# Row-by-row transfers from SP and ScalarE for 25 of the 832 gathered tiles of each sum pass of a graph network

## The chip, the cores and the metric

The kernel runs on one core of a Trainium2 chip. The metric is the time of one execution on the device in microseconds (us); the core's span in the trace is nearly the same. One program does all the work: four graph layers, one after the other, with a barrier of all engines between the parts.

## What is computed

The reference is a stack of four graph layers on 6250 nodes with 128 features and 106250 edges. The edges are sorted by their destination. Cut to what matters here, with `x` the node features:

```
edge_index = stack([src, dst])
x = layernorm(x + L0(x, edge_index, ...))             # sigmoid attention, segment_sum over dst
x = layernorm(x + L1(x, edge_index, ...))             # softmax attention over 4 heads
x = layernorm(x + L2(x, edge_index, ...))             # below
x = layernorm(x + L3(x, edge_index, edge_type, ...))  # below, two relation layers

# L2 ("gin"):  sum_hu = segment_sum(x[src], dst)
#              z = (1 + eta) * x + sum_hu, then two matmuls, relu, layernorm
# L3 ("rel1", "rel2"), twice:
#              xw  = einsum('nc,rco->rno', h, W)      # 8 relations
#              agg = segment_sum(xw[edge_type, src], dst)
```

The three sums over edges of L2 and L3, each a row gather followed by a segment sum, are the three **sum passes**. All three have the same form: for each edge, read one row of 128 float32 (512 bytes) out of a table in device memory, and add it to the row of the edge's destination.

## The kernel before

**Tiles and items.** The edge list is cut into tiles of 128 edges. There are 831 of them, filled up to 832, which is 208 units of four (`UNIT`). The destination nodes are cut into 49 blocks of 128. A tile whose edges end in two blocks is worked on twice, once for each block; such a piece of work is an **item**, and item number = tile number + number of block changes so far, at most 48. There are 880 items, 220 units of four.

**A sum pass** (`sum_items`, L883) runs these engines side by side:

- GpSimd (POOL) issues one indirect DMA for each tile (`gather_tiles`, L708, the DMA at L719). Each brings 128 rows, one into each partition, into a place of the ring `K.ring`. The ring has 64 places, so unit v reuses the places of unit v - 16. Ahead of the first DMA of unit v the issuing queue waits on `summed`, until all items of unit v - 16 are summed: its last item is (v - 16) * 4 + 3 + 48.
- SP (`tell_landed`, L724) waits for the four DMAs of each unit in turn and then adds one to `landed` (L729). It does nothing else in the pass.
- TensorE (PE) reads the four places of a unit of items out of `K.numbers` (`tile_slots`, L732), waits for `landed` (`after_landed`), and multiplies each tile with a 0/1 matrix `K.member`, which sums its rows by destination (L922).
- VectorE (DVE) makes the 0/1 matrix (`member`, L752) and adds the four results of a unit to `K.acc` (L878).
- ScalarE (ACT) has nothing to do.

**Building the numbers.** `build_graph` (L353) runs once, early. VectorE works out, among others, the block and the ring place of each item (`K.numbers`, L442 to L450), and takes six turned lists out of PSUM as TensorE produces them, one after the other (L477, L481). SP and ScalarE meanwhile load the node features (L383).

Only the order in which the code is written sets what each engine does next. There is no scheduler.

## Times and profile before

| | us |
|---|---|
| median of three runs | 6523.32 |
| lowest, highest | 6523.26, 6528.59 |
| the profiled execution | 6525.71 |
| its span in the trace | 6523.8 |
| sum pass gin, within the span | 2970 to 4020 |
| sum pass rel1, within the span | 4199 to 5235 |
| sum pass rel2, within the span | 5395 to 6435 |

The three sum passes are 48% of the span. The rest (attention pass 116 to 1270, softmax pass, and the passes over nodes) is not touched, apart from a few instructions in `build_graph`. In the rows further down, an engine's name with a q (SPq, POOLq) is its instruction queue, and "idle before <-releaser" is the time in which the engine stood still before the instruction, and what ended it.

### The profile page before, as it was taken

What the parts mean: (1) busy time and instruction counts of PE and PEld (TensorE: products, weight loads), DVE (VectorE), ACT (ScalarE), POOL (GpSimd) and SP (SyncE); (2) the same over time, 40 slices, a digit from 0 to 9 for tenths busy, and PEclk for the clock granted to TensorE, in tenths of its full rate; (3) what the DMA queues carried; (4) which work ended last, traced back from release to release, by engine and by line L of the source; (5) the groups of instructions that cost most, each with busy time, mean ns of one, the idle gap of its engine ahead of it and who ended that gap; (6) DMA issues with size and microseconds to landing.
All of it is one profiled execution on the core that took longest, in us unless ns stands there. A gap on an engine that the chain in (4) does not pass through costs nothing. (4 is left out here: it accounts for less than half of the span.)

```text
span 6523.8 us, 96974 instructions
## 1 busy us (share of the span) xinstructions
PE 3252.5 (50%) x16357; PEld 2655.8 (41%) x16358; DVE 3384.0 (52%) x10614; ACT 1022.8 (16%) x4116; POOL 4258.7 (65%) x4707
## 2 busy tenths in 40 slices
PE   4666666694444444403444446744444484444441
PEld 4555555543444444402333334433333343333331
DVE  5666666665666666674333335733333343333334
ACT  1111111133444444410000001400000020000000
POOL 3777777436766666536777775477777707777773
PEclk9777777755666656655555556855555585555555
DMA  2111111101211111111111112311111141111111
GB/s 56 49 48 48 48 48 48 31 17 45 56 50 49 50 49 49 40 34 47 52 53 52 53 53 67 135 53 53 52 53 53 52 162 54 53 53 52 53 53 41
DMA packets 210936, 352.96 MB, mean 54 GB/s; under 512 B 99057, under 2 KB 130820, under 8 KB 210692
## 3 DMA queue, kind: packets, MB, share of 16 engines
q0 software_dynamic: 134656, 279.65, 15.4%
q1 hardware_dynamic: 72332, 69.45, 3.1%
q10 hardware_dynamic: 3704, 1.63, 0.1%
q14 instruction: 216, 1.77, 0.1%
q8 instruction: 28, 0.46, 0.0%
HBM read 289.23 MB, written 61.20 MB: 54 GB/s over the span
## 5 line engine op out<-in xcount | busy, mean ns | idle before, releaser
L922 PE MATMUL bank<-ring,member 128*128 x5280 | 1355.2, 438 | 1977.0 <-SPq L729 1402.3
L878 DVE TENSOR_TENSOR acc<-acc,bank 128x128 f32 x3520 | 1005.0, 286 | 2036.2 <-PE bank L922 1617.0
L922 PEld LDWEIGHTS bank<-ring,member 128*128 128x128 f32 x5280 | 1166.1, 325 | 2165.7 <-issue 2165.7
L719 POOL DMA_INDIRECT ring<-rel_table,rel_tile x1664 | 1571.5, 944 | 667.3 <-issue 503.1
L1012 POOL DMA_INDIRECT ring<-soft_table,row_numbers x880 | 852.3, 969 | 391.0 <-issue 265.6
L719 POOL DMA_INDIRECT ring<-in_x,src_tile x832 | 844.4, 1015 | 290.5 <-issue 266.6
L719 POOL DMA_INDIRECT ring<-gin_table,src_tile x832 | 786.4, 945 | 258.3 <-issue 251.4
L1140 PE MATMUL bank<-ring,member 128*128 128x132 f32 x1760 | 426.4, 417 | 613.2 <-ACT member L1078 477.0
L1140 PEld LDWEIGHTS bank<-ring,member 128*128 128x128 f32 x1760 | 375.3, 311 | 633.6 <-issue 535.2
L752 DVE TENSOR_TENSOR member<-col,node 128x512 f32<-128x512 f32 x660 | 455.0, 690 | 39.7 <-issue 39.5
L849 PE MATMUL bank<-own,attn_member_t 128*128 x1760 | 364.8, 372 | 59.6 <-issue 53.8
L858 PE MATMUL bank<-ring,attn_gated 128*128 x1760 | 350.4, 365 | 7.0 <-DVE attn_gated L825 5.8
L849 PEld LDWEIGHTS bank<-own,attn_member_t 128*128 128x128 f32 x1760 | 310.0, 265 | 104.4 <-issue 104.4
L858 PEld LDWEIGHTS bank<-ring,attn_gated 128*128 128x128 f32 x1760 | 327.7, 278 | 19.7 <-issue 13.0
L813 DVE TENSOR_TENSOR attn_product<-bank,ring 128x128 f32<-128x128 f32 x880 | 194.6, 283 | 233.3 <-SPq L729 179.1
L1267 DVE TENSOR_TENSOR acc<-acc,bank 128x132 f32 x880 | 255.6, 290 | 106.9 <-issue 5.2
L841 PE MATMUL bank<-ident_b,attn_member_b 128*128 128x128 bf16 x880 | 104.0, 252 | 354.5 <-DVE attn_member_b L752 354.5
L1532 POOL TENSOR_TENSOR ring<-ring,affine 128x128 f32<-128x128 f32 x147 | 66.7, 453 | 282.4 <-DVE ring L1483 238.4
L841 PEld LDWEIGHTS bank<-ident_b,attn_member_b 128*128 128x128 bf16 x880 | 58.5, 109 | 404.4 <-DVE attn_member_b L752 273.9
L794 ACT ACTIVATE attn_gate<-attn_logit 128x4 f32<-128x4 f32 x220 | 45.2, 205 | 1021.3 <-DVE attn_logit L820 1021.3
L1368 ACT ACTIVATE rel_nodes_root<-rel_nodes_moments,eps 128x1 f32<-128x1 f32 x49 | 14.4, 295 | 1124.7 <-DVE rel_nodes_moments L1363 1124.7
L1603 ACT COPY rel_nodes_x_t<-bank 128x128 f32<-128x128 f32 x49 | 13.0, 265 | 1109.9 <-PE bank L1654 1109.9
(264 smaller groups left out, 4371.0 us busy)
## 6 DMA issues: line engine op xcount, KB each, us to landing
ring<-rel_table,rel_tile POOLq DMA_INDIRECT x1664, 2.5
rel_table<-gin_nodes_rows SPq DMA_DIRECT2D x49, 512.0 KB, 2.6
rel_table<-rel_nodes_rows SPq DMA_DIRECT2D x49, 512.0 KB, 2.6
ring<-soft_table,row_numbers POOLq DMA_INDIRECT x880
ring<-in_x,src_tile POOLq DMA_INDIRECT x832, 2.5
ring<-gin_table,src_tile POOLq DMA_INDIRECT x832, 2.5
soft_table<-attn_nodes_rows SPq DMA_DIRECT2D x49, 68.0 KB, 1.6
ring<-soft_table SPq DMA_DIRECT2D x49, 64.0 KB, 2.0
```

Of the source, the lines that this page charges most:

```text
L719: pool.indirect_dma_start(out=K.ring[:, at % TILE_RING, 0:D], out_offset=None, in_=table, in_offset=bass.IndirectOffsetOnAxis(ap=index[:, ...
L752: return nc.vector.tensor_tensor(K.member[:, u.s % RING, :, :] if out is None else out, bcast(K.col[:, :], 1, UNIT), K.node[:, bass.ds(u.a ...
L813: last = nc.vector.tensor_tensor(product[:, k, :], bank_q[u.s % 2][:, k * P:(k + 1) * P], at_slot(K, slot[k], D), ALU.mult)
L841: last = nc.tensor.transpose(turned_view(u)[:, k, :], member_b[:, u.s, k, :], K.ident_b[:, :])
L849: last = nc.tensor.matmul(bank_q[u.s % 2][:, k * P:(k + 1) * P], member_t[:, u.s % 2, k, :], at_block(K.own, b[k], D), start=True, stop=True)
L858: last = nc.tensor.matmul(bank_s[u.s % 2][:, k * P:(k + 1) * P], gated[:, u.s % 2, k, :], at_slot(K, slot[k], D), start=True, stop=True)
L878: nc.vector.tensor_tensor(into, into, banks[u.s % 2][:, k * P:(k + 1) * P], ALU.add).then_inc(added, 1)
L922: last = nc.tensor.matmul(banks[u.s % 2][:, k * P:(k + 1) * P], K.member[:, u.s, k, :], at_slot(K, slot[k], D), start=True, stop=True)
L1012: pool.indirect_dma_start(out=K.ring[:, u.s * CHUNK + k, 0:ROW1], out_offset=None, in_=table, in_offset=bass.IndirectOffsetOnAxis(ap=index ...
L1140: last = nc.tensor.matmul(sum_of(j, k), K.member[:, j, k, :], K.ring[:, u.s * CHUNK + j * UNIT + k, 0:W], start=True, stop=True)
L1267: nc.vector.tensor_tensor(into, into, sum_of(j, k), ALU.add).then_inc(added, 1)
L1532: nc.gpsimd.tensor_tensor(o, norm[:, u.s, :], affine[1][:, :], ALU.add).then_inc(j, 1)
```

## The change

In each of the three sum passes POOL no longer gathers the tiles 32, 64, ..., 800, which are 25 tiles. Each of them is brought as 128 transfers of one row of 512 bytes. The row number is loaded into a register, eight numbers by one load (`BURST`), and the transfer's address is taken from that register. SP brings the 12 tiles 64, 128, ..., 768, eight rows after each unit that it tells as landed. ScalarE brings the 13 tiles 32, 96, ..., 800, each in one go. The tiles whose number divides by 32 get four ring places of their own (64 to 67), which they use in turn. Tile 0 goes into the first of them and is still gathered by POOL.

For this, `build_graph` writes two edge lists (row numbers of the tables) to device memory, and each sum pass first loads one of them (448 KB) as `list_by_row`, out of which SP and ScalarE read. VectorE corrects the places in `K.numbers` (`by_hand`).

```diff
+BY_ROW, ROW_SLOTS, BURST = 32, 4, 8
@@ build_graph, sync
             load_nodes(sp, 0, NB // 2)
+            sp.dma_start(row_lists[0].rearrange("p (g c) -> p g c", c=P), src_rows[:, :, :]).then_inc(lists_kept, 16)
+            sp.wait_ge(rel_ready, 1)
+            sp.dma_start(row_lists[1], rel_i[:, :]).then_inc(lists_kept, 16)
+            sp.wait_ge(lists_kept, 2 * 16)
@@ build_graph, vector
+            nc.vector.tensor_copy(rel_i[:, :], rel_f.rearrange("p g c -> p (g c)")).then_inc(rel_ready, 1)
+            def by_hand():   # three tensor_scalar, two scalar_tensor_tensor, one tensor_tensor, each on one row of 880
...
             for a in range(len(arrays)):
+                if a == 1:
+                    by_hand()
@@ gather_tiles
         for k in range(UNIT):
             at = v * UNIT + k
+            if by_row and at % BY_ROW == 0 and at:
+                continue
+            slot = row_slot(at) if at % BY_ROW == 0 else at % TILE_RING
@@ new
+    def after_free(self, eng, T):
+        if T >= BY_ROW * (ROW_SLOTS + 1):
+            eng.wait_ge(self.summed, (T - BY_ROW * ROW_SLOTS + self.g.blocks - 1) // UNIT + 1)
+    def bring(self, eng, engine, T, first):
+        q, r = T // P, T % P
+        numbers = self.nc.values_load_multi_w_load_instructions(
+            self.list[r:r + 1, q, first:first + BURST], engines=(engine,), ...)[1]
+        for j in range(BURST):
+            eng.dma_start(self.K.ring[first + j:first + j + 1, row_slot(T), 0:D],
+                          self.table[bass.ds(numbers[j], 1), :]).then_inc(self.rows_in[T // BY_ROW % ROW_SLOTS], 16)
+    def after_landed(self, eng, T):
+        m = T // BY_ROW
+        eng.wait_ge(self.rows_in[m % ROW_SLOTS], 16 * P * (m // ROW_SLOTS + (m % ROW_SLOTS > 0)))
@@ sum_items, sync
-            tell_landed(sp, g, gathered, landed)
+            sp.dma_start(list_by_row[:, :, :], ...).then_inc(list_in, 16)
+            sp.wait_ge(list_in, 16)
+            arrived, slots = [0] * (TILE_RING // UNIT), TILE_RING // UNIT
+            for v in range(g.tile_units):
+                T, n = v * UNIT, v % slots
+                by_row = v and T % BY_ROW == 0
+                arrived[n] += 16 * (UNIT - 1 if by_row else UNIT)
+                sp.wait_ge(gathered[n], arrived[n])
+                if by_row:
+                    rows.after_landed(sp, T)
+                sp.sem_inc(landed, 1)
+                coming = (v // slots + 1) * TILE_RING
+                if coming < tiles:
+                    if n == 0:
+                        rows.after_free(sp, coming)
+                    rows.bring(sp, mybir.EngineType.SP, coming, n * BURST)
@@ sum_items, scalar
+            act.wait_ge(list_in, 16)
+            for T in range(BY_ROW, tiles, 2 * BY_ROW):
+                rows.after_free(act, T)
+                for n in range(P // BURST):
+                    rows.bring(act, mybir.EngineType.Activation, T, n * BURST)
```

GpSimd's queue in the gin pass before has one run of 832 gathers:

```order
L894 UNCONDITIONAL_BRANCH
L719 DMA ring<-gin_table,src_tile 128x128 x832
L885 UNCONDITIONAL_BRANCH
L1790 ISA
L1523 UNCONDITIONAL_BRANCH
```

The same place in the changed kernel:

```order
L960 UNCONDITIONAL_BRANCH
L754 DMA ring<-gin_table,src_tile 128x128 x807
L947 UNCONDITIONAL_BRANCH
L1880 ISA
L1612 UNCONDITIONAL_BRANCH
```

25 gathers have left GpSimd's queue. SP's queue at the gin pass before, where the waits for landed units issue nothing that is listed; L898 is the pass, L1697 and L1693 belong to the node passes on either side:

```order
L1697 DMA gin_table<-x_nodes 128x128 x7
L1308 UNCONDITIONAL_BRANCH
L898 UNCONDITIONAL_BRANCH
L885 UNCONDITIONAL_BRANCH
L1684 UNCONDITIONAL_BRANCH
L1693 DMA rel_table<-gin_nodes_rows 128x1024 x10
```

The start of SP's gin pass in the changed kernel. TENSOR_LOAD reads eight row numbers into registers; each ISA row is the register move of the one-row DMA behind it:

```order
L964 UNCONDITIONAL_BRANCH
L966 DMA gin_list_by_row<-row_list 128x896
L781 TENSOR_LOAD gin_list_by_row
L785 ISA
L785 DMA ring<-gin_table 1x128
L785 ISA
L785 DMA ring<-gin_table 1x128
L785 ISA
L785 DMA ring<-gin_table 1x128
```

Here 192 such bursts of one load, eight moves and eight DMAs came in, one between each two `landed` steps of the first 192 units. ScalarE's queue, empty in the pass before, has 208 bursts of the same kind. In `build_graph`, VectorE's rows after the first list taken from PSUM are, in the changed kernel:

```order
L504 SCALAR_TENSOR_TENSOR node<-own,bank 128x432
L482 TENSOR_SCALAR member<-acc 1x880
L483 TENSOR_SCALAR acc<-acc 1x880
L485 TENSOR_SCALAR acc<-acc 1x880
L487 SCALAR_TENSOR_TENSOR acc<-acc,numbers 1x880
L489 SCALAR_TENSOR_TENSOR member<-member,acc 1x880
L491 ISA numbers<-numbers,member 1x1760
L508 CAST src_row<-bank 128x448
```

Before, the `src_row` cast followed the `node` row at once; six instructions stand between them now.

## Rows read from the trace of the kernel before

**Rows 1.** Stretches of two sum passes: start:end, length, busy time of each engine

```profile
core 0: us, PE busy (x) PEld busy (x) DVE busy (x) ACT busy (x) POOL busy (x), PEclk, DMA share, GB/s
2970.00:4012.00 1042.00, 450.32 (x1752) 387.60 (x1752) 396.29 (x1097) 0.00 (x0) 786.36 (x832) 0.51 0.18 52
4199.00:5230.00 1031.00, 446.34 (x1736) 384.01 (x1736) 393.23 (x1088) 0.00 (x0) 778.79 (x825) 0.50 0.18 53
```

**Rows 2.** Waits in the rel1 pass, 4199 to 5230: total us, times, longest

```profile
PE bank L922 <- SPq L729: 480.4, 165, 3.8
```

**Rows 3.** The gathers' line L719: duration ns min/median/max, first and last start

```profile
L719 POOL DMA_INDIRECT ring<-rel_table,rel_tile x1664: 940/944/1431, 4199.9 to 6424.8; - x185
L719 POOL DMA_INDIRECT ring<-gin_table,src_tile x832: 940/944/1348, 2971.2 to 4009.9; - x167
```

**Rows 4.** Issues of SP's queue at the start, timeline: start us, duration us

```profile
10.65 0.23 SPq L540 DMA_DIRECT2D b<-in_L_gnn_gat_bias  x1
10.92 0.25 SPq L540 DMA_DIRECT2D fold_skip_b<-in_L_gnn_skip_b  x1
11.21 0.68 SPq L540 DMA_DIRECT2D gin_b<-in_L_gnn_b  x2
```

**Rows 5.** Line L383, whose transfers have a register in their address: whole run

```profile
L383 SPq MOVE x_nodes<-in_x x24: 29/29/29, 40.3 to 59.1; - x24
L383 SPq DMA_DIRECT2D x_nodes<-in_x x24: 347/347/411, 40.4 to 59.2; - x24
```

**Rows 6.** Line L383 in 40.3 to 42 alone, SP's and ScalarE's queue together

```profile
L383 SPq DMA_DIRECT2D x_nodes<-in_x x2: 392/402/411, 40.4 to 41.3; - x2
L383 ACTq DMA_DIRECT2D x_nodes<-in_x x2: 385/399/413, 40.4 to 41.2; - x2
```

**Rows 7.** Line L195, a load into a register on SP's queue

```profile
L195 SPq TENSOR_LOAD <-order_unsorted x1: 469/469/469, 38.1 to 38.1; - x1
```

**Rows 8.** DMA issues of the page: KB each, median us from issue to landing

```profile
rel_table<-gin_nodes_rows SPq DMA_DIRECT2D x49, 512.0 KB, 2.6
gin_table<-x_nodes SPq DMA_DIRECT2D x49, 64.0 KB, 1.6
```

**Rows 9.** Timeline of the start of the rel1 pass, POOL and PE

```profile
4199.86 0.96 POOL L719 DMA_INDIRECT ring<-rel_table,rel_tile  x1 [12.98 <-ACTq L885]
4206.94 2.07 PE L922 MATMUL bank<-ring,member 128*128 x8 [12.54 <-DVE member L752]
4266.78 2.07 PE L922 MATMUL bank<-ring,member 128*128 x8 [2.82 <-SPq L729]
4268.95 0.95 POOL L719 DMA_INDIRECT ring<-rel_table,rel_tile  x1 [0.30 <-PE bank L922]
4286.73 2.07 PE L922 MATMUL bank<-ring,member 128*128 x8 [2.86 <-SPq L729]
4289.05 2.07 PE L922 MATMUL bank<-ring,member 128*128 x8 [0.25 <-issue]
4291.69 2.07 PE L922 MATMUL bank<-ring,member 128*128 x8 [0.57 <-DVE acc L878]
```

**Rows 10.** Timeline of the end of the gin pass and the next part's start

```profile
4009.89 0.94 POOL L719 DMA_INDIRECT ring<-gin_table,src_tile  x1 [0.30 <-issue]
4016.07 1.58 DVE L878 TENSOR_TENSOR acc<-acc,bank 128x128 f32 x4 [4.57 <-PE bank L922]
4020.56 0.88 DVE L1411 SCALAR_TENSOR_TENSOR gin_nodes_z_in<-x_nodes,eta,acc 128x128 f32<-128x128 f32 x3 [2.92 <-PEq L1791]
```

**Rows 11.** Timeline of VectorE in the building of the numbers

```profile
55.90 1.07 DVE L445 TENSOR_TENSOR acc<-own 128x896 f32<-128x896 f32 x1
58.29 0.61 DVE L448 TENSOR_SCALAR numbers<-acc 1x880 int32<-1x880 int32 x1
67.64 1.14 DVE L477 SCALAR_TENSOR_TENSOR node<-own,bank 128x448 f32<-128x448 f32 x2 [2.26 <-PE bank L512]
70.99 1.14 DVE L481 CAST src_row<-bank 128x448 int32<-128x448 f32 x2 [2.21 <-PE bank L512]
74.34 1.14 DVE L481 COPY ends<-bank 128x448 f32<-128x448 f32 x2 [2.21 <-PE bank L512]
```

**Rows 12.** DMA queues of the page: packets, MB, share of 16 engines over the span

```profile
q0 software_dynamic: 134656, 279.65, 15.4%
q1 hardware_dynamic: 72332, 69.45, 3.1%
```

More of the change, by code:

```diff
@@ L705, in at_block, with row_slot, gather_tiles @@
     return t[:, bass.ds(b, 1), start:start + n].rearrange("p a d -> p (a d)")
-def gather_tiles(nc, pool, K, g, table, index, gathered, summed, opened):
+def row_slot(T):
+    return TILE_RING + T // BY_ROW % ROW_SLOTS
+def gather_tiles(nc, pool, K, g, table, index, gathered, summed, opened, by_row=False):
     slots = TILE_RING // UNIT
@@ L729, in tell_landed, with __init__ @@
         sp.sem_inc(landed, 1)
+class ByRow:
+    def __init__(self, nc, g, K, table, list_by_row, rows_in, summed):
+        self.nc, self.g, self.K, self.table, self.list, self.rows_in, self.summed = nc, g, K, table, list_by_row, rows_in, summed
+    def after_free(self, eng, T):
[4 more added lines that the diff above has]
+        numbers = self.nc.values_load_multi_w_load_instructions(
+            self.list[r:r + 1, q, first:first + BURST], engines=(engine,), min_val=0, max_val=self.table.shape[0] - 1,
+            skip_runtime_bounds_check_because="edges name nodes of the graph")[1]
+        for j in range(BURST):
[4 more added lines that the diff above has]
+        eng.wait_ge(self.rows_in[m % ROW_SLOTS], 16 * P * (m // ROW_SLOTS + (m % ROW_SLOTS > 0)))
 def tile_slots(nc, engine, K, u):
     return nc.values_load_multi_w_load_instructions(
-        K.numbers[SLOT_NO:SLOT_NO + 1, bass.ds(u.at(UNIT), UNIT)], engines=(engine,), min_val=0, max_val=TILE_RING - 1,
+        K.numbers[SLOT_NO:SLOT_NO + 1, bass.ds(u.at(UNIT), UNIT)], engines=(engine,), min_val=0, max_val=TILE_RING + ROW_SLOTS - 1,
         skip_runtime_bounds_check_because="tiles are numbered within the ring")[1]
@@ L880, in add_sums, with sum_items @@
     return add
-def sum_items(nc, g, K, name, table, index):
+def sum_items(nc, g, K, name, table, index, row_list):
     with ExitStack() as ctx:
@@ L891, in sum_items @@
         opened = M.sem("opened")
+        list_by_row = M.sb("list_by_row", [P, g.groups, P], I32)
+        list_in, rows_in = M.sem("list_in"), [M.sem(f"rows_in{b}") for b in range(ROW_SLOTS)]
+        rows = ByRow(nc, g, K, table, list_by_row, rows_in, summed)
+        tiles = g.tile_units * UNIT
         block = ctx.enter_context(nc.Block())
@@ L895, in _ @@
         def _(pool):
-            gather_tiles(nc, pool, K, g, table, index, gathered, summed, opened)
+            gather_tiles(nc, pool, K, g, table, index, gathered, summed, opened, by_row=True)
         @block.sync
         def _(sp):
-            tell_landed(sp, g, gathered, landed)
+            sp.dma_start(list_by_row[:, :, :], row_list.rearrange("p (g c) -> p g c", c=P)).then_inc(list_in, 16)
+            sp.wait_ge(list_in, 16)
[13 more added lines that the diff above has]
+                    rows.bring(sp, mybir.EngineType.SP, coming, n * BURST)
+        @block.scalar
+        def _(act):
+            act.wait_ge(list_in, 16)
[3 more added lines that the diff above has]
+                    rows.bring(act, mybir.EngineType.Activation, T, n * BURST)
         @block.vector
@@ L1767, in gnn @@
         records = nc.dram_tensor("records", (g.groups * P * P, 3), I32).ap()
+        row_lists = [nc.dram_tensor(f"row_list{j}", (P, g.groups * P), I32).ap() for j in range(2)]
         gin_table = nc.dram_tensor("gin_table", (rows, D), F32).ap()
```

29 lines of the change are left out of this document (22 added, 7 removed).

## The prediction

> **What bounds the kernel now.** I first read the stretches of the sum passes [rows 1]. In 1042 us of the gin pass TensorE is busy for 450, VectorE for 396 and ScalarE for nothing, and the DMA engines are at 18%. GpSimd shows 786 us, but its column leaves out the time between two gathers. So I take its pace from the line of the gathers [rows 3]: 832 starts from 2971.2 to 4009.9 are 1038.7 / 831 = 1.250 us from one to the next, for a duration of 0.944. The remaining 0.30 is there before each one, so a gather costs 1.25 us and GpSimd never rests. The waits agree: in the rel1 pass TensorE waits 480 us for SP's `landed` step, 165 times, at most 3.8 us [rows 2], and SP only passes on that gathers have landed. A unit of four tiles comes every 5.0 us. TensorE and VectorE need 2.3 to 2.6 us for one when it is there already: the unit at 4289.05 starts 2.32 after that at 4286.73, the next 2.64 later [rows 9]. The end of the pass follows the last gather: it starts at 4009.89, the last adds at 4016.07, and the next part at 4020.56 [rows 10]. So each gather taken off GpSimd is worth 1.25 us of the pass, as long as the 25 tiles get there in time by another way.
>
> **What goes.** 25 x 1.25 = 31.2 us in each pass, 93.7 us in three. The last tiles (801 to 831) are all gathered as before, so the tail stays.
>
> **What one row costs its queue.** It is a register move and a one-row DMA. The move is 0.029 us [rows 5]. For the DMA the nearest rows by shape are two loads of one partition on SP, 0.23 and 0.25 us, with about 0.04 between one end and the next start (10.65 + 0.23 to 10.92, 10.92 + 0.25 to 11.21) [rows 4]. These have no register in their address. The loads that have one are of 128 partitions: 0.347 us [rows 5], and 0.385 to 0.413 in the first two pairs, where SP and ScalarE issue at the same time [rows 6]. That is 0.05 more. Lower bound: 0.029 + 0.04 + 0.23 + 0.04 = 0.34. Upper bound: 0.029 + 0.04 + 0.41 + 0.04 = 0.52. I take the one-partition rows, since that is the shape, plus the 0.05 for two queues at once: 0.24 + 0.05 + 0.11 = **0.40 us a row**. A load into a register is 0.469 us and a gap, 0.51 [rows 7]; no row shows one of eight values, so I take it for the same. A burst is then 0.51 + 8 x 0.40 = 3.71 us, from 3.23 to 4.67 with the bounds.
>
> **Does it fit?** SP has one burst for each unit; a unit now takes 807 x 1.25 / 208 = 4.85 us on average. It fits, at the upper bound too (4.67 and about 0.1 for the waits). ScalarE has 16 bursts for a tile, 59.4 us (51.7 to 74.7). It owes one in 64 tiles, which GpSimd passes in 62 x 1.25 = 77.5 us. It fits as well. SP's `landed` step stands behind the burst of the unit before, and TensorE waits for that step; with 3.71 in 4.85 it is back in time in the steady state.
>
> **The start of the pass.** This is where the new waits are. ScalarE can start only when the list is in: an issue of 0.4 and the 2.6 us of a 512 KB transfer [rows 8], together 3.0 us; TensorE's first unit comes 7.1 us after the first gather anyway (4206.94 - 4199.86) [rows 9], so that load hides from SP. Tile 32 is then complete at 3.0 + 59.4 + 2.0 (a 64 KB landing is 1.6 [rows 8], and a little) = 64.4 us. Its unit, number 8, would be there at about 7.1 + 8 x 5.0 - 1.25 = 46. So TensorE stands for some 18 us. That by itself costs nothing; it costs only what GpSimd then waits. GpSimd's next condition is for unit 16: last item 3 + 48 = 51, thirteen units summed. Before, the thirteenth unit starts at 4266.78 and ends at 4268.85, and GpSimd's row at 4268.95 names it as releaser [rows 9]. Tile 64 itself runs at 4199.86 + 80, so there are some 11 us in hand. Now SP tells unit 8 at 64.4 and unit 12 four bursts later, each 3.71 + 0.1: 79.6. TensorE is through at 79.6 + 2.2 = 81.8. GpSimd is done with its 63 gathers before tile 65 at 63 x 1.25 = 78.8. It loses **3.0 us**, once in each pass, 9 us in all. After that SP gains over a unit in each unit time, and every further tile of ScalarE has a head start. With 0.34 us a row the sums are 56.7, 69.9, 72.1 and nothing is lost; with 0.52 they are 79.7, 98.8, 101.0 and 22 us are lost in each pass. Each 0.01 us more a row costs 160 rows' worth, 1.6 us a pass, once the 11 us are used up.
>
> **Building the numbers.** The cast of the list (0.63) falls into VectorE's 2.26 us wait before 67.64 [rows 11]. `by_hand` is three operations of 0.61 and three of about 1.07 [rows 11], near 5.3 us with its waits. It starts at 68.8 and ends at 74.1, in place of a wait of 2.21 us. The list `src_row` is then taken at 74.1 to 75.2 rather than to 72.1, and TensorE, which needs that bank for the array after next, waits from about 74.3. That makes 1 us. The wait of 2.21 us that hides the rest comes with each array. SP's two list stores end near 70, long before the part does.
>
> **The DMA engines.** 3200 rows a pass are at most two packets each. 72332 packets of the hardware queues took 3.1% of 16 engines' 6523.8 us, 0.045 each [rows 12]. Even if all the rows fell on one engine that is 288 us of about 1010, beside its 18% [rows 1]. It would be at 47%. I take it for nothing.
>
> A rule speaks against the change. Rows first: the DMA engines are at 18% [rows 1] while the gathers' issue fills the pass [rows 3], so here the issue is what is short. The Trainium skill, DMA: Bandwidth & Descriptors, section Issuing engines are not separate DMA queues, says that DMAs of several engines share the same 16 DMA engines, and that starting them from several saves only sequencer time, "which is usually small relative to the DMA itself". By that the sum would be 0 and the time 6523; by the rows it is the 1.25 us each. I go by the rows, since the saving it calls small is the whole pass here.
>
> **The sum.** 93.7 - 9.0 - 1.0 = 83.7 us. The profiled execution (6525.7, span 6523.8) goes to 6442.0; it lies 2.4 above the median, so against the median of 6523.3 it is **6439.6, say 6440**. From 0 to 22 us lost a pass it is 6431 to 6498.
>
> **Rivals.**
>
> First, a row costs near the upper bound, 0.52. For it: the only rows with a register in the address and both queues busy show 0.41 for the DMA [rows 6]. Against it: they have 128 partitions, and one-partition ones are 0.23 [rows 4]. Stall 22.2 a pass: 6523.3 - 93.7 + 66.6 + 1 = 6497.
>
> Second, the one that ends slower: the two queues shut each other out while a DMA is issued, so that the rows of SP and ScalarE take turns. Place: ScalarE's tile, 16 x (0.51 + 8c). It decides from where that passes 77.5 us, c = 0.54. If a DMA of 0.25 must wait for one of the other queue's, the row is 0.11 + 2 x 0.25 = 0.61, say 0.60: 85 us a tile, 13 tiles 1105, and 5 us for the list and landing, then the last eight units at 2.5 each: TensorE ends at 1130 where it now ends at 4016 - 2971 = 1045. That is 85 us more a pass, 6523 + 255 + 1 = 6779. Against it: the first pairs at once cost 0.05 more, not 0.35 [rows 5, 6]. For it: after the first pairs the two queues hardly meet, with 24 in 19 us each, so no row shows both at full pace.
>
> The Trainium skill, Perfetto Trace Analysis, section DMA Instruction — HWDGE (DVE, Sync), has this as a rule: the block that generates descriptors is shared by the issuing sequencers and locked while it works. By that rule the time would be the 6779 above if the lock covers the whole issue; rows 6 bear out only a part of it.
>
> Third, GpSimd's own pace suffers from 9600 small transfers beside it. 3% on its 1.25 us would be 30 us a pass and eat everything: 6523. For it there is no row; gathers of three passes all run at 1.25 with nothing beside them, so it is untried. Against it: DMA at 18%.
>
> That the change does not do what it says is shut out: the queue has 807 gathers in the place of 832.
>
> **How the numbers follow.** Forecast 0.65 (6428 to about 6475), first rival 0.17 (to 6503), second 0.11, third 0.05, and 0.02 below. The range goes from the end without a stall, a little under 6431, to just above the first rival: 6428 to 6502. A measurement of this kernel can tell about 0.2%, 13 us, from no change. Faster by more than that: 0.65 + 0.02 + 0.15 of the first rival's 0.17 = 0.82. Within: its other 0.02 and 0.04 of the third rival = 0.06. Slower: the second rival's 0.11 and the last 0.01 of the third = 0.12.
>
> **What would show it.** GpSimd's gathers in a pass start 806 steps of 1.25 us apart, but for one gap of 0 to 6 us near tile 65. SP's and ScalarE's row DMAs take 0.27 to 0.31 us, a burst 3.7, a ScalarE tile 59. TensorE has one wait of about 18 us near 45 us into the pass and then runs at SP's burst pace, about 3.8 us a unit, for ten units or so. It is wrong if row DMAs are over 0.4 us, if ScalarE's tiles follow each other without a rest, or if the gathers' pace leaves 1.25.

## Result, and the profile after

| | us |
|---|---|
| changed kernel, median of five runs (lowest, highest) | 6490.92 (6490.22, 6494.99) |
| kernel before, the runs beside it, median of five | 6528.24 (6523.26, 6530.76) |
| ratio, 95% interval | 0.9947 (0.9932 to 0.9961) |
| profiled execution of the changed kernel | 6494.99 |

The change makes the kernel faster, by 0.53%, some 35 us (37 between the two medians, 30.6 between the two spans in the traces). The forecast was 84 us. The sign and the range held, but more than half of the gain is missing. Two steps of the forecast failed: the time that GpSimd loses before tile 65 was put at 9 us in three passes and is 34.3, and the steps between gathers, put at an unchanged 1.25 us, lose another 29.1.

The page of the changed kernel, its span and its queues:

```profile
span 6493.2 us, 126912 instructions
q0 software_dynamic: 132256, 274.73, 15.2%
q1 hardware_dynamic: 82268, 74.12, 3.3%
q10 hardware_dynamic: 13688, 4.21, 0.3%
```

and the third of these queues before the change:

```profile
q10 hardware_dynamic: 3704, 1.63, 0.1%
```

The span is 30.6 us shorter. Against [rows 12] the indirect queue has 2400 packets less, and two other queues have some 20000 more, yet their share of the DMA engines is only 3.6%.

Now the stretches of the gin and rel1 passes, in the columns of [rows 1]:

```profile
core 0: us, PE busy (x) PEld busy (x) DVE busy (x) ACT busy (x) POOL busy (x), PEclk, DMA share, GB/s
2974.00:4006.00 1032.00, 447.67 (x1752) 385.14 (x1752) 396.32 (x1097) 0.00 (x0) 772.72 (x807) 0.51 0.19 54
4192.00:5222.00 1030.00, 449.96 (x1752) 387.22 (x1752) 396.43 (x1097) 0.00 (x0) 770.82 (x807) 0.51 0.19 54
```

TensorE and VectorE do the same work as before and the DMA share is 0.19 instead of 0.18. GpSimd has 25 gathers less in each pass. But 807 gathers at 1.25 us would take 1007.5 us from first to last start. The line of the gathers, which answers to [rows 3], shows that they took longer:

```profile
L754 POOL DMA_INDIRECT ring<-rel_table,rel_tile x1614: 938/944/1461, 4191.8 to 6395.2; - x180
L754 POOL DMA_INDIRECT ring<-gin_table,src_tile x807: 938/944/1456, 2973.7 to 4003.4; - x162
...
  PE bank L1011: 111.7, 254
```

From 2973.7 to 4003.4 are 1029.7 us, 22 us too many. The last row says that GpSimd waited 111.7 us for TensorE's sums, in 254 waits (before, the same view shows 5.2 us in 17). Most of these are the usual 0.30 us ahead of a gather, now put down to TensorE: 254 x 0.30 = 76. The other 35.5 us are three long waits, one in each pass. I took the distance from each gather to the next out of the same records. The excess over 1.25 us a gather falls into two kinds:

| pass | first to last start | one gap, before tile 65 | the rest, in single gathers |
|---|---|---|---|
| gin | 1029.8 | 11.5 | 10.8 (42 of them over 1.3 us) |
| rel1 | 1027.3 | 11.2 | 8.6 |
| rel2 | 1028.8 | 11.6 | 9.7 |
| sum | | 34.3 | 29.1 |

That closes the account: -93.7 + 34.3 + 29.1 = -30.3 for the three passes. The steps before the change were together 1.5 us shorter than 1.25 each, so it is -28.8. The gin pass starts 2.5 us later (2973.7 instead of 2971.2), and the time from each pass's last gather to the next pass, or to the end, is together 4.2 us shorter. That is -30.5, against -30.6 in the span. Of the 2.5 us, the building of the numbers costs 1.05: from the `node` row to the list `starts` it was 67.64 to 77.69 and is 68.65 to 79.75, and in the experiments with the same building code it is 11.1 us too. The rest comes and goes: with that same code the first attention gather starts between 116.0 and 118.0 and the gin pass between 2968.5 and 2975.8.

**The gap.** The waits in 2973 to 4012 are where it shows first (total us, times, longest):

```profile
PE bank L1011 <- SPq L976: 428.9, 139, 26.7
POOL ring L754 <- PE bank L1011: 35.9, 80, 11.8
```

In [rows 2] the longest wait for SP was 3.8 us. Now one is 26.7, and GpSimd has one of 11.8. The timeline places both: first TensorE's, for unit 8 (with tile 32) and unit 12, and then GpSimd's.

```profile
2980.76 2.07 PE L1011 MATMUL bank<-ring,member 128*128 x8 [195.25 <-DVE member L814]
...
3044.57 2.07 PE L1011 MATMUL bank<-ring,member 128*128 x8 [26.72 <-SPq L976]
3048.67 2.07 PE L1011 MATMUL bank<-ring,member 128*128 x8 [2.02 <-DVE acc L940]
...
3061.39 2.07 PE L1011 MATMUL bank<-ring,member 128*128 x8 [2.40 <-DVE member L814]
```

```profile
3051.54 0.94 POOL L754 DMA_INDIRECT ring<-gin_table,src_tile  x1 [0.30 <-issue]
3064.27 0.94 POOL L754 DMA_INDIRECT ring<-gin_table,src_tile  x1 [11.79 <-PE bank L1011]
```

This is the place and the order that the prediction described: tile 32 comes late, unit 12 is summed late, GpSimd stands before tile 65. Only the size is another: 11.5 us instead of 3.0.

**Single gathers.** In the middle of the pass, timeline of GpSimd and VectorE:

```profile
3154.03 0.95 POOL L754 DMA_INDIRECT ring<-gin_table,src_tile  x1 [0.30 <-issue]
3155.13 0.69 DVE L814 TENSOR_TENSOR member<-col,node 128x512 f32<-128x512 f32 x1
3155.28 1.35 POOL L754 DMA_INDIRECT ring<-gin_table,src_tile  x1 [0.30 <-issue]
3156.95 0.94 POOL L754 DMA_INDIRECT ring<-gin_table,src_tile  x1 [0.31 <-issue]
```

The gather at 3155.28 starts on time, lasts 1.35 instead of 0.94 us, and the next is late by as much. It started while VectorE's `member` operation ran, which had 0.54 us left. Over the three passes the delay goes with this one thing (medians, us):

| `member` starts so long after a gather's start | left of it when the next gather starts | gathers | delay |
|---|---|---|---|
| 0.60 | 0.04 | 71 | 0 |
| 0.70 | 0.14 | 46 | 0.01 (up to 0.07) |
| 0.80 | 0.24 | 25 | 0.12 |
| 0.90 | 0.34 | 15 | 0.22 |
| 1.02 | 0.46 | 31 | 0.33 |
| 1.12 | 0.56 | 17 | 0.43 |
| 1.20 | 0.63 | 13 | 0.50 |
| 1.23, just ahead of the next gather | 0.72 | 7 | 0 |

So the gather is late by what is left of `member` less some 0.12 us, at most by 0.515 here. A `member` that starts under 0.04 us ahead of the gather does nothing. Of the 708 gathers that start while an add of VectorE runs (L940, one operand in PSUM), none is late by more than 0.02 us. Three more gathers, one a pass right behind the gap, wait 0.21 to 0.38 us for TensorE. Before, `member` ran as often, but at a harmless place. Timeline of before in the rel1 pass:

```profile
4505.51 0.69 DVE L752 TENSOR_TENSOR member<-col,node 128x512 f32<-128x512 f32 x1 [0.22 <-issue]
4506.11 0.94 POOL L719 DMA_INDIRECT ring<-rel_table,rel_tile  x1 [0.30 <-issue]
4507.36 0.94 POOL L719 DMA_INDIRECT ring<-rel_table,rel_tile  x1 [0.30 <-issue]
```

It ends 0.09 us after the gather's start, and the next one is on time. Four gathers a unit at 1.25 us kept this place, unit after unit.

**The price of a row.** The moves and DMAs of line L785 in the changed kernel:

```profile
L785 ACTq MOVE ring<-gin_table x1664: 29/29/29, 2976.4 to 3898.4; - x185
L785 ACTq DMA_DIRECT2D ring<-gin_table x1664: 228/229/536, 2976.5 to 3898.4; - x185
L785 SPq DMA_DIRECT2D ring<-gin_table x1536: 224/225/324, 2980.9 to 3932.3; - x192
L785 ACTq FUSED_REGOPS  x4992: 37/37/43, 2976.4 to 6289.5; - x200
```

and the loads of eight numbers in front of them, line L781 of the same kernel:

```profile
L781 ACTq TENSOR_LOAD <-gin_list_by_row x208: 547/828/967, 2975.8 to 3894.2; - x104
L781 SPq TENSOR_LOAD <-gin_list_by_row x192: 683/688/879, 2980.0 to 3928.5; - x192
```

A row comes every 0.385 us on ScalarE and every 0.408 on SP, where the prediction had 0.40. A load of eight is 0.83 and 0.69 us, not 0.47. On ScalarE the first DMA behind a load takes 0.46 too, so that from one burst to the next it is 4.17 us (SP, where it has no time to wait: 4.11) and the load's part of it 4.17 - 8 x 0.385 = 1.09. A ScalarE tile takes 67.4 to 68.1 us from its first load to the end of its last DMA.

### The profile page after: what moved, and what is told of

It reads as the page before. It is cut to its first block and busy times, and to the rows that moved or that the text cites. A ratio compares the mean times of both kernels' runs of the same rounds, so it can differ in the third digit from the quotient of the medians.

```text
span 6493.2 us, 126912 instructions
## 1 busy us (share of the span) xinstructions
PE 3250.7 (50%) x16357; PEld 2654.2 (41%) x16358; DVE 3390.0 (52%) x10621; ACT 1023.8 (16%) x4116; POOL 4215.0 (65%) x4632
## 5 line engine op out<-in xcount | busy, mean ns | idle before, releaser
L940 DVE TENSOR_TENSOR acc<-acc,bank 128x128 f32 x3520 | 1004.9, 285 | 2006.8 <-PE bank L1011 1552.6
L754 POOL DMA_INDIRECT ring<-rel_table,rel_tile x1614 | 1543.2, 956 | 674.2 <-issue 438.9
L754 POOL DMA_INDIRECT ring<-gin_table,src_tile x807 | 773.0, 958 | 262.8 <-issue 221.8
L1152 ACT COPY peak<-soft_node_u 128x4 f32 x880 | 170.0, 193 | 105.7 <-ACT peak L1152 13.8
```

The lines of the kernel that those rows point to most:

```text
L754: pool.indirect_dma_start(out=K.ring[:, slot, 0:D], out_offset=None, in_=table, in_offset=bass.IndirectOffsetOnAxis(ap=index[:, at:at + 1] ...
L940: nc.vector.tensor_tensor(into, into, banks[u.s % 2][:, k * P:(k + 1) * P], ALU.add).then_inc(added, 1)
L1152: nc.scalar.copy(K.peak[:, bass.ds(registers[0][k], 1), :].rearrange("p a h -> p (a h)"), node_u[:, u.s % 2, k, TOPMOST, :]).then_inc(peak ...
```

## The experiments

Four theories go by letters in the expectations. **A**: the gap before tile 65 comes from tile 32, whose ScalarE transfers end too late, and from nothing else. **C**: a single slow gather is one that starts while VectorE's two-input `member` runs. **D**: the small transfers themselves slow the gathers, which is the third rival of the prediction. **E**: `member` gets to that place because SP's burst, 4.11 us, is longer than the three gathers of a unit with a hand-brought tile, 3.75 us, so that SP tells this unit late. (B and F are spelled out in the expectation that has them.) In the changed kernel 2.87 and 2.99 us pass from the last gather of a unit to SP's step where the unit's number leaves 0 or 1 when divided by 8, and 2.49 in the others; before it was 2.47 for all. These are medians of the gin pass, up to the start of the step's record; single steps come up to 3.9 us behind in every kernel, before too.

The length of that record shows a second wait, which E leaves out. SP's step of unit 48 and of unit 56:

```profile
L976 SPq EVENT_SEMAPHORE  x1: 1309/1309/1309, 3229.4 to 3229.4; - x1
L976 SPq EVENT_SEMAPHORE  x1: 28/28/28, 3268.8 to 3268.8; - x1
```

In each unit that divides by 16 the missing tile is SP's own, and the step stands 1.1 to 1.5 us until the rows of SP's last burst have landed. The median end of the step is there 4.20 us behind the unit's last gather and in the unit after it 3.36; where only the burst's length counts (8, 24, 40, ...) it is 2.87, then 2.52. Of the 29.1 us of excess some 8 fall in the first 32 units, while SP catches up, some 15 in the eight units from each that divides by 16 on, and some 6 in the other eights.

The time of before beside e1 to e4 was 6527.86 us, beside e6 to e9 6529.38, and beside e10 and e11 6522.13 (medians). Excess means: over 1.25 us a gather, for gin, rel1 and rel2, without the gap.

### Tile 32 gathered by GpSimd

```diff
-            if by_row and at % BY_ROW == 0 and at:
+            if by_row and at % BY_ROW == 0 and at > BY_ROW:
-                by_row = v and T % BY_ROW == 0
+                by_row = T > BY_ROW and T % BY_ROW == 0
-            for T in range(BY_ROW, tiles, 2 * BY_ROW):
+            for T in range(3 * BY_ROW, tiles, 2 * BY_ROW):
```

> The changed kernel, but tile 32 of each sum pass is gathered by GpSimd again, so 24 tiles come by rows and ScalarE begins with tile 96. Theory A (the gap of 11.4 us in GpSimd's gathers at tile 65 of each pass comes from tile 32, which ScalarE completes 71 us into the pass): the gap goes, one gather of 1.25 us comes back, 3 x (11.4 - 1.25) = 30 us less than the changed kernel, near 6460 us. Theory B (the gap comes from SP's slower landed steps, or moves on to ScalarE's next tile, 96): a gap of 5 us or more stays somewhere in the pass, and the time stays near 6490.

Measured: 6457.25 us, ratio 0.9895 (0.9878 to 0.9911). No pass has a gap, and the excess is 12.4, 5.9 and 6.7 us. The changed kernel is 34 us slower than this one, and its three gaps were 34.3, and of what is left, 4.1 us less excess and 3.8 more for one more gather in each pass cancel out. A holds: without tile 32 on ScalarE there is no gap. The slow gathers are a second matter, since most of them stay.

### No `member` operation

A memset of one column stands in its place; the sums are not the reference's.

```diff
-                member(nc, K, u).then_inc(member_ready, 1)
+                nc.vector.memset(K.member[:, u.s, 0, 0:1], 0.0).then_inc(member_ready, 1)
```

> The changed kernel, but in the sum passes VectorE's 0.69 us operation that makes the 0/1 matrix is left out (a one-column memset stands in its place), so the sums are not the reference's. Theory C (a gather that is due while this operation runs starts late, by what is left of it; some 10 us a pass beyond the gap): the gathers' excess over 1.25 us outside the gap falls from about 10 us to under 2 in each pass; 25 to 30 us less than the changed kernel, near 6463. Theory D (the 3200 one-row transfers of a pass slow the gathers beside them): the 10 us stay, and the time is within 6 us of the changed kernel's 6491.

Measured: 6468.03 us, ratio 0.9909 (0.9892 to 0.9925). The gaps stay, 11.8, 12.4 and 12.4 us. The excess goes to 1.2, 1.1 and 1.1, with one step over 1.3 us. The gathers' line of this kernel:

```profile
L754 POOL DMA_INDIRECT ring<-gin_table,src_tile x807: 941/947/985, 2969.9 to 3990.5; - x162
```

The longest gather is 0.985 us, where the changed kernel has 1.456, with all 3200 row transfers of a pass still there. C holds, and D falls. The gain on the changed kernel is 23 us, a little under the expected 25 to 30, as the gaps grew by some 2.

### All tiles gathered, the rows brought beside them

GpSimd gathers all 832 tiles; SP and ScalarE bring their 25 into four places that nobody reads, and SP waits for a tile's rows 32 tiles later.

```diff
-            gather_tiles(nc, pool, K, g, table, index, gathered, summed, opened, by_row=True)
+            gather_tiles(nc, pool, K, g, table, index, gathered, summed, opened)
-            eng.dma_start(self.K.ring[first + j:first + j + 1, row_slot(T), 0:D],
+            eng.dma_start(self.K.ring[first + j:first + j + 1, row_slot(T) + ROW_SLOTS, 0:D],
-                if by_row:
-                    rows.after_landed(sp, T)
+                if T > BY_ROW and T % BY_ROW == 0:
+                    rows.after_landed(sp, T - BY_ROW)
```

> GpSimd gathers all 832 tiles as before; SP and ScalarE bring the same 3200 rows a pass as in the changed kernel, but into four further places that nobody reads, and SP waits for a tile's rows 32 tiles later. So all the row traffic is there, and the phase of the units is as before. Theory C (VectorE's operation, not the rows): the gathers keep 1.25 us with under 2 us of excess a pass; the time is that of the kernel before plus the 2 us of the number building, 6525 to 6530. Theory D (row traffic): an excess of about 10 us a pass, near 6558.

Measured: 6533.74 us, ratio 1.0008 (0.9999 to 1.0018). The gathers' line:

```profile
L754 POOL DMA_INDIRECT ring<-gin_table,src_tile x832: 941/947/1442, 2973.3 to 4015.3; - x167
```

The whole cost of the transfers, loads and SP's bursts, without the saving, is 6 us, within what can be told from nothing. The time was expected at 6525 to 6530 and the excess under 2 us a pass; it is 3.3, 3.2 and 2.0 us, a miss. Some 5 of these 8.5 us are 18 gathers that started under `member`; the rest is a step of 1.252 us in the median where it was 1.249, and the kernel below in which no row is brought has 1.251. So D has little left. It also fits E: units of four gathers last 5.0 us, longer than SP's burst, and SP is in time (2.5 us in the median, in the units that divide by 8 or 16 too).

### Neither gathered nor brought

GpSimd leaves out the 25 tiles and nobody brings them.

```diff
-                if by_row:
-                    rows.after_landed(sp, T)
                 sp.sem_inc(landed, 1)
-                coming = (v // slots + 1) * TILE_RING
-                if coming < tiles:
-                    if n == 0:
-                        rows.after_free(sp, coming)
-                    rows.bring(sp, mybir.EngineType.SP, coming, n * BURST)
...
-            for T in range(BY_ROW, tiles, 2 * BY_ROW):
-                rows.after_free(act, T)
-                for n in range(P // BURST):
-                    rows.bring(act, mybir.EngineType.Activation, T, n * BURST)
```

> The changed kernel, but nobody brings the 24 + 1 tiles (the places keep old contents, so the sums are not the reference's); the list loads and GpSimd's 807 gathers stay. It is what the change could give at best. Theories A and C: no gap at tile 65, and the phase between gathers and VectorE still shifts at every 32nd tile, so some excess stays, 2 to 8 us a pass: 6525 - 94 + 6 to 24 = 6437 to 6455. Theory D: the rows were the cause, so no excess at all, under 1 us a pass: near 6431.

Measured: 6433.17 us, ratio 0.9854 (0.9837 to 0.987). The passes are 1009.1, 1008.4 and 1008.5 us from first to last gather, and the excess is 1.6, 0.9 and 1.0. This is the floor for the change: 94.7 us less than before, against the 93.7 of 75 x 1.25. My expectation of 2 to 8 us of excess in a pass was wrong. I had thought that units of three gathers would bring `member` to the bad place by themselves. They don't: SP's step follows the last gather by 2.48 us in the median here, whatever the unit. It takes SP's burst too, and this is what E was formed on. Taken alone, so small an excess is what D expected; it is the run without `member` that speaks against D.

### `member` in four pieces

On top of the first experiment, the operation of 128 x 512 becomes four of 128 x 128.

```diff
-                member(nc, K, u).then_inc(member_ready, 1)
+                for k in range(UNIT):
+                    last = nc.vector.tensor_tensor(K.member[:, u.s, k, :], K.col[:, :],
+                                                   K.node[:, bass.ds(u.at(UNIT, k), 1)].broadcast_to([P, P]), ALU.is_equal)
+                last.then_inc(member_ready, 1)
```

> The kernel with tile 32 gathered by GpSimd, and VectorE's operation that makes the 0/1 matrix of a unit cut into four, one for each tile, some 0.25 us each in place of 0.69. SP's bursts stay as in the changed kernel. Theory C with a lock for one operation's length: a gather that is due waits at most 0.25 us in place of 0.5, so the excess falls to less than half, 1 to 5 us a pass; 6440 to 6452. If instead the gather waits until VectorE is idle: the four operations follow each other without a gap, last some 1.0 us, and the excess stays or grows, 6455 to 6470.

Measured: 6447.37 us, ratio 0.9873 (0.9856 to 0.9889). The excess is 3.5, 4.4 and 4.6 us, together 12.5 instead of 25.0. The groups of lines in 3150 to 3900 show VectorE's pieces of 286 ns beside the gathers' mean:

```profile
L754 POOL DMA_INDIRECT ring<-gin_table,src_tile x599 | 568.4, 949 | 182.7 <-issue 165.9 <-PE bank L1014 16.8
...
L998 DVE TENSOR_TENSOR member<-col,node 128x128 f32<-128x128 f32 x656 | 147.5, 286 | 8.9 <-issue 8.9
```

The longest gather is 1.112 us instead of 1.456. A gather now loses at most the rest of one piece. VectorE works longer (4 x 0.286 = 1.14 against 0.69) and the pass is still faster, so it is the length of one operation that costs GpSimd, not the work. C holds.

### ScalarE loads 16 numbers at a time

The changed kernel, with ScalarE's bursts doubled; SP keeps eight.

```diff
-                for n in range(P // BURST):
-                    rows.bring(act, mybir.EngineType.Activation, T, n * BURST)
+                for n in range(P // 16):
+                    rows.bring(act, mybir.EngineType.Activation, T, n * 16, 16)
```

> The changed kernel (tile 32 by ScalarE), but ScalarE reads sixteen row numbers with one load in place of eight. In the changed kernel's trace a burst of eight takes ScalarE 4.17 us, of which eight rows at 0.385 are 3.08 and the load with the first transfer behind it 1.09 us. Theory F (that 1.09 is paid for each load, not for each number): a tile takes 8 x 1.09 + 128 x 0.385 = 58 to 60 us in place of 66.7, tile 32 is complete 7 us earlier and the gap in GpSimd's gathers falls from 11.4 us to 4 to 5; about 20 us less than the changed kernel, near 6470. Rival (it grows with the count of numbers): the tile stays near 66 us and the time near 6491.

Measured: 6478.08 us, ratio 0.9921 (0.9904 to 0.9937). The gaps are 7.5, 6.3 and 6.3 us instead of 11.5, 11.2 and 11.6. The time was expected near 6470. ScalarE's loads, and the gather behind the gap:

```profile
L781 ACTq TENSOR_LOAD <-rel_list_by_row x208: 1186/1300/1499, 4188.2 to 6263.2; - x104
```

```profile
3058.06 0.94 POOL L754 DMA_INDIRECT ring<-gin_table,src_tile  x1 [7.83 <-PE bank L1011]
```

A load of 16 is 1.30 us, one of eight 0.83. So a load is some 0.36 us and 0.06 for each number, neither of one price nor wholly by number. A tile takes 62.5 to 63.2 us instead of 67.4 to 68.1; I had expected 58 to 60, and a gap of 4 to 5. The direction is that of A: some 5 us less on the tile take 4.0 to 5.3 off the gap. The size shows that a load has a price by the number too, and this is what the prediction lacked.

### SP without a burst ahead of a three-gather unit, first try

To test E, tile 32 goes to GpSimd and SP's 128 rows are spread over bursts of 9 and 10, with none after the units whose successor has only three gathers.

```diff
-                    rows.bring(sp, mybir.EngineType.SP, coming, n * BURST)
+                    sizes = [9, 9, 10, 9, 9, 9, 9, 0] * 2
+                    if sizes[n]:
+                        rows.bring(sp, mybir.EngineType.SP, coming, sum(sizes[:n]), sizes[n])
```

> The kernel with tile 32 gathered by GpSimd, and SP's 128 rows of a tile put into 14 of its 16 units: bursts of 9 or 10 rows, and none after the units 7 and 15 of each 16, behind which a unit of three gathers comes 3.75 us later. Theory E (the remaining slow gathers come because a burst of 4.1 us holds SP's landed step back behind the unit of three gathers, and VectorE's operation then falls on a gather's start): the lag from a unit's last gather to its landed step is 2.5 us everywhere, the excess of the gathers falls from 6 to 12 us to under 3 us a pass; 10 to 25 us less than the kernel with tile 32 on GpSimd, 6432 to 6447. Rival (the shift of phase at the three-gather units is enough by itself, or ScalarE's transfers are behind it): the excess stays, near 6457.

Measured: 6492.43 us, ratio 0.9945 (0.9928 to 0.9961), and an excess of 21.8, 17.6 and 14.7 us. A miss. The loads tell why:

```profile
L781 SPq TENSOR_LOAD <-gin_list_by_row x168: 904/2052/2394, 2979.1 to 3950.4; - x168
```

The median load takes 2.05 us, one of eight 0.69. It is not the ninth number that costs this. By their place in the burst's tile, the loads of nine that start at number 0, 28, 64 or 92 take 0.91 to 0.94 us, the other loads of nine, which start at 9, 37, 46, 55, 73, 101, 110 or 119, 2.05, and those of ten, from 18 and 82, 2.26 (medians of 36 loads each). So a load is dear when its start doesn't divide by four; all loads of eight and of 16 start at multiples of eight. This is read from the trace; no run moved the start alone. A burst comes only every 5.9 us, more than a unit's 5.0, and SP's step is 16 to 20 us behind the unit's last gather in the median of each pass. This doesn't test E as it was meant. It does show that an SP which is late makes more slow gathers, not fewer.

The same with `member` in four pieces:

> Tile 32 by GpSimd, SP's bursts of 9 and 10 rows with none ahead of a three-gather unit, and the 0/1 matrix made in four operations: the three changes together. If theories A, C and E hold, each pass is its 808 gathers at 1.25 us and nothing else: 6525 + 2 - 90 = 6437 less some microseconds of shorter ends of the passes, 6430 to 6440, equal to the kernel with even bursts alone within 5 us. If the split costs TensorE or VectorE more than it saves, it is slower than that by 5 us or more.

Measured: 6490.8 us, ratio 0.994 (0.9923 to 0.9956). The excess falls to 5.3, 5.5 and 6.1 us, as C has it, but the time stays. GpSimd is faster, but SP is not, and its step is now 23 to 24 us behind. It holds TensorE and with it the end of each pass: from the last gather of gin to the first of rel1 it is 200.8 us, where the changed kernel has 188.4. The expected 6430 to 6440 was missed for this reason.

### The same with loads of eight

SP has no burst after every eighth unit, and ScalarE brings the two bursts of eight that are then missing from each of SP's tiles. Tile 32 goes to GpSimd.

```diff
-                    rows.bring(sp, mybir.EngineType.SP, coming, n * BURST)
+                    if n % 8 != 7:
+                        rows.bring(sp, mybir.EngineType.SP, coming, n * BURST)
...
-            for T in range(BY_ROW, tiles, 2 * BY_ROW):
+            for T in range(2 * BY_ROW, tiles, BY_ROW):
                 rows.after_free(act, T)
-                for n in range(P // BURST):
+                for n in range(P // BURST) if T % TILE_RING else (7, 15):
```

> Tile 32 by GpSimd, and SP issues no rows after the units 7 and 15 of each 16, ahead of a three-gather unit; ScalarE takes those two bursts of eight rows of each of SP's tiles, so every load is of eight numbers again (the run with loads of nine and ten had made SP's loads 2.05 us long, and so said nothing on theory E). Theory E (SP's burst holds the landed step back behind the three-gather unit, which moves VectorE's operation onto a gather's start): the lag from a unit's last gather to its landed step is near 2.5 us for every unit, also those whose number divides by 8 and the next (2.86 and 2.55 with tile 32 on GpSimd, 2.87 and 2.99 in the changed kernel); the excess falls under 3 us a pass; 6435 to 6447. Rival (ScalarE's or SP's transfers delay the gathers by themselves, or the three-gather unit is enough): excess 6 to 12 us as before, near 6457.

Measured: 6435.98 us, ratio 0.9865 (0.9849 to 0.9881). Passes of 1011.7, 1010.8 and 1009.0 us, an excess of 2.9, 2.0 and 0.2. SP's step follows the last gather by 2.47 to 2.50 us in the median of every place of a unit among eight, and its record ends at once. Gathers in 3150 to 3900 as groups of lines, first this kernel:

```profile
L754 POOL DMA_INDIRECT ring<-gin_table,src_tile x599 | 568.6, 949 | 182.7 <-issue 161.9 <-PE bank L1012 20.7
```

and the changed kernel:

```profile
L754 POOL DMA_INDIRECT ring<-gin_table,src_tile x594 | 569.6, 959 | 181.1 <-issue 161.6 <-PE bank L1011 19.5
```

In the same 750 us this kernel starts five gathers more. The same 24 tiles are brought as with tile 32 on GpSimd, at the same pace; only the places of the bursts have changed, and the excess goes from 25.0 to 5.1 us. So it is SP's burst ahead of a three-gather unit that brings the slow gathers. E holds as far as that. It is not all: the edit takes away both things by which that burst delays SP's step, its length, which is E, and the landing of the last rows in the units that divide by 16. No run takes them apart; by the trace of the changed kernel more of the excess lies where both meet. This version is the fastest that brings every tile: 86 us less than the kernel before beside it. It is 3 us above the kernel in which nobody brings them, or 9 if each is compared with the kernel before beside it.

With `member` in four pieces on top:

> The same, with VectorE's operation in four parts. If theory E holds there is little left to save, so it equals the kernel without the split within 4 us, 6432 to 6445. If the rival holds, it saves half of the excess, as with SP's bursts unchanged (6447), so about 10 us less than the kernel without the split.

Measured: 6439.48 us, ratio 0.9872 (0.9856 to 0.9889), excess 3.5, 1.7 and 2.9. Nothing more is gained, as there are hardly any slow gathers left for the pieces to help.

## Why the prediction was right and where it was wrong

**The bound: right.** GpSimd's gathers set the pass and each is worth 1.25 us. Without the 25 tiles the kernel is 94.7 us faster, against the 93.7 of the sum.

**The row: right in size, partly by luck.** It is 0.385 and 0.408 us, against 0.40. But the DMA alone is 0.229 and 0.225, not 0.29 and outside the 0.27 to 0.31 that were to be seen. A register operation that no term had (FUSED_REGOPS, 0.037, with the time around it) made up for it. SP and ScalarE issue at once without the 0.05 on top.

**The load: wrong.** The step was "no row shows one of eight values, so I take it for the same", 0.51 us. With what it holds up behind it, it is 1.09 on ScalarE. Had I bounded it as I bounded the row, the tile's 51.7 to 74.7 us would have been wider still. The measured tile lies inside, as the gap of 11.4 lies between the 0 and 22 that the row's bounds alone had given. The Trainium skill, DMA: Bandwidth & Descriptors, section Latency and other measured facts, gives `tensor_load` a floor of some 600 ns. The loads here agree as far as eight numbers take 688 and 828 ns, but [rows 7] is a single load of 469, under that floor, and the measurement decides.

**The gap: right in kind, wrong in size.** It is 11.4 us a pass, not 3.0. Counted from the first gather, unit 8 starts at 70.8 instead of 64.4, through 16 loads. The four bursts to unit 12 add 1.6 more, at 4.2 instead of 3.8 each, so that unit ends at 89.7 instead of 81.8. From there to the gather at 3064.27 it is another 0.8 us, in each of the three passes, which the sum had at nothing. GpSimd was free at 79.0, as expected (78.8). That is 34.3 us in three passes instead of 9.0: 25 us of the missing gain. SP then needed 20 units to be in time again, not ten: a burst of 4.11 us in a unit of 4.85 makes good 0.7 us, and even the 3.81 of the prediction would have made good 1.0 us and not "over a unit".

**Gathers keep their 1.25 us: wrong.** This step was only in the third rival, at 0.05, and there with a cause that the runs reject: "9600 small transfers beside it". Rows beside full gathers cost at most some 4 us a pass against before. What costs is VectorE's `member` on a gather's start, brought there by SP's burst ahead of a three-gather unit. 29 us are lost so. The prediction had named it as a sign of being wrong "if the gathers' pace leaves 1.25", but with no price. The row that should have warned me was in the profile of before. These are the gathers of its attention pass:

```profile
L719 POOL DMA_INDIRECT ring<-in_x,src_tile x832: 938/945/1454, 116.0 to 1245.3; - x167
```

1129.3 / 831 = 1.36 us a gather, and 319 of them are over 1.3. "Gathers of three passes all run at 1.25 with nothing beside them" left out the fourth pass, which is slower with many operations of VectorE beside it. Its trace shows which of them. Two gathers of before, each with the operation that runs at its start:

```profile
603.42 0.68 DVE L820 TENSOR_REDUCE attn_logit<-attn_product 128x4 f32<-128x512 f32 x1
603.62 0.94 POOL L719 DMA_INDIRECT ring<-in_x,src_tile  x1 [0.30 <-issue]
604.37 0.69 DVE L825 TENSOR_TENSOR attn_gated<-attn_member_b,attn_gate 128x512 f32<-128x512 bf16 x1
604.86 1.01 POOL L719 DMA_INDIRECT ring<-in_x,src_tile  x1 [0.30 <-issue]
```

The reduce has one input and 0.48 us left, and the gather lasts 0.94. The product has two inputs in SBUF and 0.20 left, and it lasts 1.01. All gathers of the pass sorted so:

| VectorE at the gather's start | gathers | late by over 0.05 us | excess, us |
|---|---|---|---|
| two SBUF inputs: `attn_gated` (L825) | 192 | 177 | 53.2 |
| two SBUF inputs: `attn_member_b` (L752) | 151 | 141 | 38.0 |
| one SBUF input: the reduce L820 | 203 | 0 | -0.4 |
| one operand in PSUM: L813, L878 | 89 | 0 | -0.2 |
| nothing, or a memset | 195 | 0 | -0.3 |

So all of that pass's excess, 90 us, lies under two-input operations, and the delay is again, in the median, what is left of them less 0.12 to 0.13. It is the same effect, as far as a trace can tell; no run took VectorE's work out of that pass.

**SP back in time "in the steady state": wrong in every eighth unit.** 3.71 was set against an average of 4.85 us. But the average hides the unit of three gathers, 3.75, and SP's burst is 4.11. In every 16th unit SP also waits some 1.3 us for its own last rows to land, which the prediction had at nothing.

**The building of the numbers: right.** It costs 1.05 us, against 1.0.

**The second rival falls.** Both queues run at once at full pace with 225 to 229 ns a DMA. In the changed kernel there is no shut-out to be seen. The Trainium skill, Perfetto Trace Analysis, section DMA Instruction — HWDGE (DVE, Sync), names VectorE's and Sync's sequencers as those that share the block; for Sync's and ScalarE's, these rows show no wait at it.

**The rule weighed against the change.** Bringing tiles from other queues did save only issue time, as the Trainium skill, DMA: Bandwidth & Descriptors, section Issuing engines are not separate DMA queues, says. But that time is not small here: 75 gathers less are worth 94.7 us, at a DMA share of 0.18.

So 83.7 - 25.3 - 29.1 = 29.3. The steps of before, 1.5 us under 1.25 each, and the later start, 1.5 us more than the forecast 1.0, leave 26.3, and the three shorter ends add 4.2: 30.5, against 30.6 in the span. **Left open**: why the ends are shorter. From the last gather to VectorE's first operation of the next part it was 10.7, 10.4 and 10.3 us and is now 9.0, 8.8 and 9.0. With all 832 tiles gathered and the rows brought beside them it stays at 10.4 to 10.7, and with neither it is 8.7 to 9.1, so it goes with the gathers that are left out and not with the rows. Nor was it tried why the start of a load matters, nor which of the two delays of SP's step costs how much.

## What to carry to other kernels

Where an engine issues back to back and all else has slack, taking issues off it pays in full; but look at what those issues kept in step, and set a helper's burst, with the landing it waits for, against the shortest interval it has to fit, not against the mean. For a price that no row shows, a load of eight numbers here, take bounds as for every other term. And when a pass is to run at a known pace, look in the profile for a pass with the same instruction at another pace, and explain that one first.

## What was not expected of the hardware

- An indirect DMA of GpSimd that starts while a VectorE operation with two SBUF operands runs is held for what is left of that operation less some 0.12 us: up to 0.515 us of the 0.69. The attention pass of the kernel before shows the same for its 318 late gathers, and for none of the 203 that start under a reduce with one input. With pieces of 0.286 us the longest gather goes from 1.456 to 1.112 us, and without the operation to 0.985. The Trainium skill, SBUF — State Buffer, section SBUF: two separate sides, has the port pair that the two engines share as a lock that whichever starts first holds for its whole instruction, for two-input operations of VectorE against a GpSimd operation that reads SBUF. The traces agree, with the numbers above, and show that this indirect DMA is one of those.
- Loads into registers cost by the number and by the start: on ScalarE 0.83 us for eight and 1.30 for 16; on SP 0.69 for eight, 0.91 for nine that start at a multiple of four, and 2.05 for nine that don't.
- The first DMA behind a load on ScalarE takes 0.46 us, the others 0.23; on SP it is 0.26 and 0.225.
- A gather of GpSimd that waits for TensorE's sums starts 0.81 us after the end of the last matmul, in all three passes of the changed kernel.
